# A routed transformer block on one core: light end reordered, recurrent phase prepared in the last heavy body, last heavy batch placed by one-hot products

### What is the reference?

```python
x = x + attention(layernorm(x))          # 8 batches x 512 tokens x 256
x = x + routed_ffn(layernorm(x))         # f = 0
x = x + hawk(layernorm(x))               # gates, convolution, recurrence over 512 tokens
x = x + routed_ffn(layernorm(x))         # f = 1

def routed_ffn(x):
    light_out = ffn(x, gamma_light, w1_light, ...)           # hidden 128, all tokens
    sel_scores, sel_idx = coor_descent_route(x, token, 256)  # 50 logsumexp steps, then top 256 of 512
    routed_out = ffn(x[sel_idx], gamma_heavy, ...)           # hidden 1024, chosen tokens
    routed_out = routed_out * sel_scores[..., None]
    heavy_out = zeros_like(x).at[batch_range, sel_idx].set(routed_out)
    return light_out + heavy_out
```

### Which lines change?

Attention transposes batch b + 2 before it projects batch b, and the low part of x is split before the residual; the scores are accumulated straight into their array, without a copy.

```diff
                     keys_values(b + 1, range(1, T))
-                project(b)
                 if far:
                     turn(b + 2, w.xn, s.a_xn, s.a_tp)
+                project(b)
...
-                                       accum_out=u.s4[:, t:t + 1]).then_inc(step, 1)
-    v.wait_ge(step, base + 3 * T + 1)
-    nc.vector.tensor_copy(g.score[:, cols], u.s4[:, :]).then_inc(step, 1)
+                                       accum_out=g.score[:, bass.ds(b * T + t, 1)]).then_inc(step, 1)
     wait_apart(v, g.loaded, step, base + FFN_STEPS)
```

```diff
-                up(b, b % PAIR)
-            down(B - 2, 0)
+                    up(b, b % PAIR)
             pe.wait_ge(r.r_step, base + STEPS)
...
+            up(B - 1, 1)
+            spread_ranks(nc, pe, f, 0, rank_rows, s, g, kept)
+            down(B - 2, 0)
             down(B - 1, 1)
-            spread_ranks(nc, pe, f, 0, rank_rows, s, g, kept)
-            spread_ranks(nc, pe, f, 1, rank_rows, s, g, kept)
...
-                if b > 0:
+                if 0 < b < B - 1:
                     gelu(b - 1, (b - 1) % PAIR)
                 if b == WINDOW_END:
                     logarithm(0)
                     exponents(1)
+                if b == B - 1:
+                    logarithm(WINDOWS - 1)
+                    act.wait_ge(r.r_step, base + STEPS - 3)
+                    nc.scalar.activation(exps, d[:, :], ACT.Exp, scale=1.0 / EPS_ROUTE).then_inc(r.r_exp, 1)
                 lo_y(b, b % PAIR)
                 if b >= PAIR:
                     take(b - 2)
-            logarithm(WINDOWS - 1)
-            act.wait_ge(r.r_step, base + STEPS - 3)
-            nc.scalar.activation(exps, d[:, :], ACT.Exp, scale=1.0 / EPS_ROUTE).then_inc(r.r_exp, 1)
             act.wait_ge(r.r_kt, f + 1)
             nc.scalar.activation(kept.col[:, :, :].rearrange("p b t -> p t b"), kc[:, 0:B * T].rearrange("p (t b) -> p t b", t=T),
                                  ACT.Copy).then_inc(r.r_kcol, 1)
+            gelu(B - 2, 0)
             gelu(B - 1, 1)
...
             v.wait_ge(r.r_const, CONSTS * (f + 1))
-            chosen_rows(nc, v, f, 0, 0, rank_rows, s, kept)
-            v.wait_ge(r.r_next, 16 * (f + 1))
-            for t in range(T):
-                rank(nc, v, f, 1, t, kept.keys[:, 1, :], s, g, kept)
-            coefficients(nc, v, f, 1, s, kept)
-            chosen_rows(nc, v, f, 1, 1, rank_rows, s, kept)
+            chosen_rows(nc, v, f, 0, 0, rank_rows, s, g, kept)
```

```diff
             down(B - 1, 1, 2)
-            down(B - 1, 1, 3)
-            if hawk_ln is not None:
+            if hawk_ln is None:
+                down(B - 1, 1, 3)
+                pe.wait_ge(s.b_eq, SLOTS)
+                for i, (rows, ready) in enumerate(((o_h, s.b_oh), (o_l, s.b_ol))):
+                    pe.wait_ge(ready, 1)
+                    for k in range(SLOTS):
+                        for t in range(T):
+                            mm = nc.tensor.matmul(hid[t // 2][:, (t % 2) * C:(t % 2 + 1) * C], equal[:, k, t * P:(t + 1) * P], rows[:, k, :],
+                                                  start=i == 0 and k == 0 and t % 2 == 0, stop=i == 1 and k == 1, skip_group_check=True)
+                            if i == k == 1:
+                                mm.then_inc(s.b_sp, 1)
+            else:
                 pe.wait_ge(s.b_ygl, n0 + B)
                 pe.wait_ge(s.b_num, IDX_STEPS * (n0 + B))
                 pe.wait_ge(sh.h_xn, T)
...
                     for t in range(T):
                         mm = nc.tensor.transpose((yg, rank_rows)[k][:, t * P:(t + 1) * P], hawk_x.xn[:, t, k * P:(k + 1) * P], g.ident[:, :])
                     mm.then_inc(sh.h_tp, 1)
+                down(B - 1, 1, 3)
         @block.scalar
         def _(act):
...
                 gelu(b, 1)
+                if hawk_ln is not None and not more:
+                    hawk_root(nc, act, 0, g, hawk_ln, sh.h_ln3, sh.h_sd3)
...
             steps(body)(act)
-            output(B - 1, 1)
             if hawk_ln is not None:
-                hawk_root(nc, act, 0, g, hawk_ln, sh.h_ln3, sh.h_sd3)
                 for k in range(KC):
                     act.wait_ge(sh.h_tp, k + 1)
                     nc.scalar.activation(hawk_x.xt_h[:, k, :], (yg, rank_rows)[k][:, :], ACT.Copy).then_inc(sh.h_xhi, 1)
+                act.wait_ge(s.b_dn, PAIRS * (n0 + B))
+                act.wait_ge(s.b_join, B)
+                nc.scalar.activation(last_output(hawk_x)[:, :, :], acc[1][:, :].rearrange("p (k c) -> p k c", k=SLOTS), ACT.Copy).then_inc(s.b_o, 1)
+            else:
+                act.wait_ge(s.b_dn, PAIRS * (n0 + B))
+                nc.scalar.activation(o_h[:, :, :], acc[1][:, :].rearrange("p (k c) -> p k c", k=SLOTS), ACT.Copy).then_inc(s.b_oh, 1)
...
+                    if hawk_ln is not None:
+                        hawk_scales(nc, v, 0, g, hawk_ln, sh.h_ln3, sh.h_sd3)
+                    else:
+                        for k in range(SLOTS):
+                            nc.vector.tensor_scalar(equal[:, k, :], rank_rows[:, :], kept.slots[:, k:k + 1], None, ALU.is_equal).then_inc(s.b_eq, 1)
                 if more2:
-                    coefficients(nc, v, f, b + 2, s, kept)
+                    coefficients(nc, v, f, b + 2, s, g, kept)
                 if more:
...
+                if prev2 and more:
                     moments(b - 2)
+            v.wait_ge(r.r_next, 16 * (f + 1))
+            ranks(1, range(T))
+            coefficients(nc, v, f, 1, s, g, kept)
             lo_gathered(0, 0)
+            chosen_rows(nc, v, f, 1, 1, rank_rows, s, g, kept)
             v.wait_ge(r.r_all, 16 * (B - 2) * (f + 1))
             steps(body)(v)
-            combine(B - 2)
-            moments(B - 2)
             if hawk_ln is not None:
-                v.wait_ge(s.b_join, B)
-                hawk_variances(nc, v, 0, g, hawk_ln, sh.h_ln3)
-                hawk_scales(nc, v, 0, g, hawk_ln, sh.h_ln3, sh.h_sd3)
                 for k in range(KC):
                     v.wait_ge(sh.h_xhi, k + 1)
                     nc.vector.tensor_tensor(hawk_x.xt_l[:, k, :], (yg, rank_rows)[k][:, :], hawk_x.xt_h[:, k, :].bitcast(F32), ALU.subtract).then_inc(sh.h_xlo, 1)
-            combine(B - 1)
+            else:
+                v.wait_ge(s.b_oh, 1)
+                nc.vector.tensor_tensor(o_l[:, :, :], acc[1][:, :].rearrange("p (k c) -> p k c", k=SLOTS), o_h[:, :, :].bitcast(F32), ALU.subtract).then_inc(s.b_ol, 1)
+                combine(B - 2, 0)
+                for t in range(T):
+                    col = (B - 1) * T + t
+                    v.wait_ge(s.b_join, n0 + B)
+                    v.wait_ge(s.b_sp, 2 * (t // 2) + 2)
+                    nc.vector.scalar_tensor_tensor(g.x[:, col, :], hid[t // 2][:, (t % 2) * C:(t % 2 + 1) * C], g.coef[:, B - 1, t:t + 1],
+                                                   g.x[:, col, :], ALU.mult, ALU.add).then_inc(s.b_x, 1)
         @block.gpsimd
```

GpSimd and the DMA queue of the heavy phase:

```diff
                 if more2:
                     gather_rows(nc, pool, f, b + 2, par, token_rows, s, kept)
-                join(b)
-
+                if more:
+                    join(b + 1)
+            gather_rows(nc, pool, f, 1, 1, token_rows, s, kept)
+            join(0)
             steps(body)(pool)
...
             if hawk_ln is not None:
                 pool.wait_ge(s.b_x, T)
                 pool.wait_ge(sh.h_ln3, 1)
                 hawk_norm(nc, pool, 0, g, hawk_x.xn, hawk_ln, sh)
-            scatter(B - 1)
         @block.sync
         def _(sp):
-            def load(b):
-                sp.wait_ge(s.b_x, T * (n0 + b))
-                sp.wait_ge(s.b_sca, 16 * SLOTS * (n0 + b + 1))
-                sp.dma_start(back[:, :, :], token_rows.tiles[:, bass.ds(b * T, T), :]).then_inc(s.b_ld, 16)
-
-            load(0)
-            with sp.Fori(1, B) as b:
+            def load(b, par):
+                n = n0 + b
+                if not early(b, 2) or f:
+                    sp.wait_ge(s.b_x, T * (n - 1))
+                sp.wait_ge(s.b_sca, 16 * SLOTS * (n + 1))
+                sp.dma_start(backs[par][:, :, :], token_rows.tiles[:, bass.ds(b * T, T), :]).then_inc(loads(par, s), 16)
...
-    return slice(0, (B - 1) * T) if n == 0 else slice((B - 1) * T, B * T)
+    return slice(0, (B - 3) * T) if n == 0 else slice((B - 3) * T, B * T)
```

```diff
+                if isinstance(b, int) and b == 0:
+                    act.wait_ge(ffn.b_x, T * B)
                 for j in range(KH):
                     nc.scalar.activation(w.al[:, j, :], w.sf[:, j, :], ACT.Exp, scale=g.decay[:, j:j + 1]).then_inc(s.h_alpha, 1)
...
+                if isinstance(b, int) and b == 1:
+                    hawk_root(nc, act, 1, g, ln, s.h_ln3, s.h_sd3)
...
+                if isinstance(i, int) and i == 0:
+                    combine_rows(nc, v, B - 1, B - 1, 1, last_rows(w)[B - 1], ffn, g)
+                    v.wait_ge(ffn.b_x, T * B)
+                    row_moments(nc, v, B - 1, g, ffn.b_mom)
+                    hawk_variances(nc, v, 1, g, ln, s.h_ln3)
```

(65 more changed lines are left out.)

79 lines of the change are left out of this document (51 added, 28 removed).

### Where does the old version spend its time?

One profiled execution on the slowest core, in us unless ns is written; L12 is line 12 of the kernel. 1 busy time (PEld: TensorE's weight loads), 2 busy tenths in 40 slices (PEclk: granted clock), 3 DMA queues, 4 the chain that ended last, 5 costly groups with the idle time before them and its releaser, 6 DMA issues. The chain is left out here.

```text
span 866.0 us, 13219 instructions
## 1 busy us (share of the span) xinstructions
PE 681.3 (79%) x4168; PEld 604.3 (70%) x4168; DVE 645.8 (75%) x1552; ACT 472.6 (55%) x868; POOL 360.8 (42%) x287
## 2 busy tenths in 40 slices
PE   3999888938854999955989999998934794599992
PEld 2788777826744999954768777786733684499992
DVE  5568998588943598874549999999978885457843
ACT  4434333228852555532677898887552794255560
POOL 4832442029611545533154346533333951055442
PEclk9999999968886999996998999999975887699997
DMA  9101000003220112111000000000000312013334
GB/s 344 71 18 55 0 0 0 1 0 122 74 86 25 62 62 85 67 56 36 1 0 2 1 2 0 0 0 1 1 0 1 137 59 92 19 61 116 117 122 145
DMA packets 28608, 44.17 MB, mean 51 GB/s; under 512 B 2304, under 2 KB 23296, under 8 KB 27920
## 3 DMA queue, kind: packets, MB, share of 16 engines
q1 hardware_dynamic: 25344, 35.16, 11.8%
q0 software_dynamic: 3072, 8.39, 2.9%
q10 hardware_dynamic: 144, 0.02, 0.0%
HBM read 26.76 MB, written 16.81 MB: 50 GB/s over the span
## 5 line engine op out<-in xcount | busy, mean ns | idle before, releaser
L1246 ACT ACTIVATE h_gh<-h_hid,g_vec 128x256 fp32r<-128x256 f32 x128 | 61.1, 477 | 93.4 <-PE h_hid L87 93.4
L1290 DVE TENSOR_TENSOR h_gl<-h_hid,h_gh 128x512 fp32r<-128x512 f32 x64 | 44.1, 689 | 52.2 <-ACT h_hid L1247 41.9
L954 DVE SCALAR_TENSOR_TENSOR k_ind<-l_exp,l_u,l_kth 8x512 f32<-8x512 f32 x100 | 73.9, 739 | 4.8 <-ACT l_exp L906 1.3
L87 PE MATMUL h_hid<-h_yg_h,g_w_h 128*128 128x256 f32 x256 | 75.2, 294 | 2.8 <-DVE h_yg_l L1282 2.8
L1784 POOL TENSOR_TENSOR h_si<-h_si,h_xc 128x512 f32<-128x512 f32 x21 | 34.9, 1681 | 100.3 <-ACT h_si L1582 100.3
L87 PE MATMUL h_acc<-g_w_h,h_gh 128*128 128x256 f32 x256 | 72.3, 282 | 2.1 <-DVE h_gl L1290 2.1
L87 PE MATMUL h_hid<-h_yg_h,g_w_l 128*128 128x256 f32 x256 | 73.7, 288 | 0.0
L87 PE MATMUL h_hid<-h_yg_l,g_w_h 128*128 128x256 f32 x256 | 73.6, 287 | 0.0
L87 PE MATMUL h_acc<-g_w_l,h_gh 128*128 128x256 f32 x256 | 72.1, 282 | 0.0
L87 PE MATMUL h_acc<-g_w_h,h_gl 128*128 128x256 f32 x256 | 72.1, 282 | 0.0
L1127 POOL DMA_INDIRECT k_y<-tokens,k_to_gather x32 | 35.1, 1095 | 83.2 <-DVE k_to_gather L1117 43.8
(11 more groups left out here) (327 smaller groups left out, 2358.4 us busy)
## 6 DMA issues: line engine op xcount, KB each, us to landing
tokens<-k_y SPq DMA_DIRECT2D x16, 512.0 KB, 2.8
k_keys<-tokens SPq DMA_DIRECT2D x16, 512.0 KB, 4.1
k_keys<-key_rows SPq DMA_DIRECT2D x14, 256.0 KB, 4.4
out<-g_x SPq DMA_DIRECT2D x7, 512.0 KB, 3.5
g_x<-in_x SPq DMA_DIRECT2D x2, 1536.0 KB, 12.1
raw_ff<-in_w SPq DMA_DIRECT2D x2, 1152.0 KB, 17.1
raw_ff<-in_gw SPq DMA_DIRECT2D x1, 1152.0 KB, 4.9
g_x<-in_x SPq DMA_DIRECT2D x2, 512.0 KB, 5.3
```

The lines of the kernel that those rows point to most:

```text
L87: mm = nc.tensor.matmul(out, st, mv, start=first and n == 0, stop=last and n == len(flat) - 1, skip_group_check=True)
L954: nc.vector.scalar_tensor_tensor(junk, exps, u, w.kth[:, 0:1].broadcast_to([B, N]), ALU.min, ALU.mult, accum_out=w.u[:, (j + 1) % 2:(j + 1 ...
L1246: nc.scalar.activation(w.gh[:, p, u % 2, :], whole, ACT.Gelu, bias=g.b1[:, u:u + 1])
L1290: nc.vector.tensor_tensor(w.gl[:, p, :, :], hid[p][:, :].rearrange("p (u s) -> p u s", u=2), w.gh[:, p, :, :].bitcast(F32), ALU.subtract). ...
```

### What were the times without the change?

| what | value |
|---|---|
| time, median of 3 runs | 862.88 us (861.52 to 865.51) |
| the profiled execution's own time | 867.75 us |
| its span | 866.0 us |
| PE / PEld busy | 681.3 us (79%) / 604.3 us (70%) |
| VectorE (DVE) busy | 645.8 us (75%) |
| ScalarE (ACT) busy | 472.6 us (55%) |
| GpSimd (POOL) busy | 360.8 us (42%) |
| mean granted TensorE clock | 0.898 of full |

### What happened to the run time?

The kernel now needs 4.3% less time.

The changed kernel took 827.77 us (median of 4 runs, 824.29 to 831.98) and the kernel before 864.19 us beside it: ratio 0.9574, 95% interval 0.9506 to 0.9642, faster. Run once more it took 826.62 us against 865.98 us, ratio 0.955 (0.9501 to 0.9599). The predicted time was 829 us. The profiled execution of the changed kernel took 824.29 us with a span of 822.6 us; it was the quickest of its four.

The account below looks back on a forecast made before the run. Chains of small steps at four joints were taken to keep matmuls waiting, TensorE being nearly continuous inside loops. Gains 10 + 18 + 6 + 2 = 36 us, less 2 for square-root table loads, gave 829 us, range 819 to 842.

Parts of the forecast that it names:

- Light ends: End of both light phases: first heavy transposes start some 9 us earlier, 3 to 4 us given back; net 5 us each, 10 us.
- Start of the recurrent phase: Heavy-to-recurrent boundary: phase starts near 383 us, 19 us earlier; half-busy VectorE takes in combines and moments; counted 18 us.
- Last end: Kernel end: matmuls, one subtraction and two combines need about 6 us in place of scatter, reload and combine; gain 6 us.
- Attention order and dropped copies: Attention reorder and the dropped score copies: together 2 us.
- The way in which nothing would have been gained: Joints: TensorE restarts at half clock, second gather stalls longer, moved combines hold first recurrent scans; about 868 us, slower 0.01.

### Why was the prediction right in the total and wrong in its shares?

Measured: the changed kernel took 827.8 us against 864.2 us before, ratio 0.957; 829 us was predicted. **The main cause is that the serial small steps at the joints between the phases were taken off TensorE's path; a second one is that small VectorE steps are no longer held by GpSimd's passes, which is measured for the dropped score copies (9.4 us in the old attention order).** With the light end, the start of the recurrent phase, the last end and the attention order all put back, and only the small items left in (no score copies, exponentials in place in PSUM, two buffers for the loads), the kernel took 849.7 us (ratio 0.981, 0.975 to 0.988): about 17 us come from the small items and 23 us from the four parts. That the total came out right is luck: the start of the recurrent phase was counted some 11 us too high and the attention reorder brought a loss, while the small items were counted some 15 us too low.

1. **Light ends, predicted 10 us.** The mechanism was right: ScalarE's table load moved ahead of the logarithm, for which VectorE's wait fell from 4.10 to 0.27 us. Putting the light ends back cost 12 us (838.3 us). The heavy phase's first transposes were to start 9 us earlier, with 3 to 4 us given back: by the stages of the two kernels they start 10.3 and 11.2 us earlier, and 3.5 and 3.9 us are given back up to the first heavy output. Moving the ranking and gather of batch 1 out of the light phase alone is worth under 2 us a phase (827.0 us with it put back, against 826.6 us). The boundary moves 5.7 us forward, and the first heavy output takes 4 to 5 us longer, as TensorE waits for those ranks and that gather (2 us each); the granted clock from 250 to 256 us was 0.50.

2. **Start of the recurrent phase, predicted 18 us: the step that failed.** The gap before its first matmul shrank as forecast, from 21.5 to 0.9 us. But with that part put back the kernel took only 6 to 7 us more (832.8 us). The step that failed is that VectorE, counted as half busy in the next 40 us, would take in the moved combines and moments nearly free of charge. In the kernel before it was busy for 24.5 of those 40 us, and for 12.2 of the first 15 us, and the moved steps came to lie beside GpSimd passes and in front of work that TensorE needs. In figures, the recurrent phase grew by 7.7 us and the end of the heavy phase by 5.2 us, in three places:
   - At the start of the recurrent phase the combine stands in front of the first convolution and of the split that TensorE's second batch needs. Two GpSimd passes stretched it from 1.67 to 5.72 us, and TensorE waited 5.83 us in place of 1.87 us and went on at half clock. With the moved combines and moments shrunk to 16 of 256 columns that wait was 1.87 us again, and the kernel took 821.7 us, 5 us less.
   - Some 75 us into the phase stand the moved norm scales of the last three batches, for which the prediction had no term. Three steps over 128x12 numbers took 1.2 to 1.3 us each beside a GpSimd pass, against 0.17 us for such a step outside one; ScalarE waited for them, and TensorE waited 4.92 us in place of 1.39 us and restarted at a granted clock of 0.55 (over 6 us). The stretch around this wait took 33.2 to 35.2 us in every kernel with the new start, the one with the shrunk combines among them, and 27.7 us in every kernel with the old one: some 6 us, the larger part of the phase's growth. No run put the scales back alone, so that their slowness is the cause is read from the chain of waits.
   - In the last heavy body 1.9 us are a wait for the norm on GpSimd, behind which TensorE's transposes stand, and 1.1 us those transposes, moved rather than removed. A combine there took 4.68 us beside the norm's two passes in place of 1.67 us. The remaining 2 us of the 5.2 us were not parted.

3. **Last end, predicted 6 us: right by the stage.** From the last accumulator copy to the end 14.7 us became 7.8 us: sixteen matmuls in 2.14 us and four combining steps in 1.65 us stand for a scatter, a load and a combine. No run undid this alone; with it and the three other parts put back the stage was 14.5 us again.

4. **Attention order and dropped copies, predicted 2 us: the second term that was mis-sized.** At its usual 0.17 us a copy is worth next to nothing. In the attention loop it took 1.9 us on average, because it ran beside GpSimd's pass. In the old order the copies cost 9.4 us (820.0 us without, 829.4 us with them), in the new order 1 us. The reorder itself gains nothing once the copy is gone: with it undone the kernel took 820.0 us (ratio 0.9455 against 0.955), so it seems to cost 7 us. The profiled executions do not show where (spans of 821.0 and 822.4 us; the first was the longest of its kernel's four, the second the shortest), and the cause stays open. The two items that had no term at all, exponentials in PSUM and double-buffered loads, bring most of the remaining 8 us of the small items; they were not parted.

5. **The way in which nothing would have been gained** was said to be TensorE restarting at half clock behind the joints, a longer stall on the second gather, and the moved combines holding the recurrent phase. Each was found; together they return some 20 us (3.5 and 3.9 us in the two light ends, 5.2 and 7.7 us around the recurrent start), not all that the joints brought.

The single parts (12, 6 to 7, 7 and about -7 us) and the small items (17 us) add to 35 or 36 us, the whole change measured 36 and 39 us. With intervals of 2 to 6 us on each run this neither shows nor excludes an interaction of the parts beyond that of copy and order.

The Trainium skill, page "SBUF — State Buffer", section "Who interferes with whom", says that VectorE and GpSimd share one pair of SBUF ports under an exclusive lock, taken by copies that can run in a two-port mode and, for reads, by VectorE instructions with two SBUF inputs, and not by those with at most one SBUF input outside these modes. The traces here agree: the copy of 128x4 took 2.29 in place of 0.17 us and the combine of two SBUF tensors 5.72 in place of 1.67 us, each beside a GpSimd pass, while an update of 8x1 numbers took 1.38 us beside a pass with both operands in SBUF, and 0.14 us beside one with one operand moved to PSUM. Which mode a copy ran in is not shown by any trace here.

### What carries over to other kernels?

Price a small VectorE step by its longest row, not by its mean: look at what GpSimd runs beside it, and drop it, or move one of its operands to PSUM, where it stands in front of a step that TensorE waits for. When work is moved past a phase boundary, ask which steps of the next phase it now precedes, and what GpSimd runs beside it there; slack averaged over the phase is no answer. A change of many parts that lands on the predicted total proves none of them: undoing them one by one, and then all together, is what showed that the smallest edits carried nearly half, and that one of the parts seems to cost time.

### What did the runs show of the hardware?

- A VectorE copy of 128x4 numbers took 2.29 us when it met a GpSimd pass of 2.38 us over 128x1024, and 0.17 us otherwise; one of 128x8 took 2.47 us beside passes of 1.91 and 1.89 us, and three steps over 128x12 took 1.29, 1.20 and 1.19 us beside passes of 3.76 us together.
- Two kernels that differ only in that copy had attention stages of 184.1 and 191.5 us, 7.4 us for six copies that took 11.4 us; the same instructions as in the faster one took 181.3 us in a third kernel. TensorE's waits for the low split of the inputs in that stage were 3 (4.3 us) without the copy and 7 (10.8 us) with it, and its granted clock over 140 to 160 us was 1.00 without and 0.91 with it.
